# Attention with top-32 keys and a mixture of experts on eight cores: expert parts, norms and gates at new places, unit products between waits, and a reordered last stage

**Profiler page.** How to read it: one execution, slowest core, us unless ns; L and a number is a source line. 1 busy time by engine, 2 the same in 40 slices (tenths; PEclk the granted TensorE clock), 3 DMA queues, 4 the chain that set the end, 5 groups by cost and what they waited for, 6 DMA issues and landing times. The chain is left out here.

```text
span 222.8 us, 5076 instructions; the slowest of 8 cores (220.7 to 222.8 us)
## 1 busy us (share of the span) xinstructions
PE 192.7 (86%) x1447; PEld 162.4 (73%) x1447; DVE 202.2 (91%) x792; ACT 147.0 (66%) x440; POOL 140.4 (63%) x324
## 2 busy tenths in 40 slices
PE   7997999697899999999796896987998987498894
PEld 7876877586678877867575685776897877397793
DVE  4899999996999999999999999999999999962374
ACT  2559787427879877786776658576678595822350
POOL 3687999959855775756844653546849839842200
PEclk9999999859999999999999999999999999759999
DMA  4696000000000000000000000000000000000000
GB/s 123 148 250 215 1 1 3 0 0 3 3 0 0 3 0 3 3 1 3 0 1 0 15 1 0 0 3 1 3 1 1 15 0 0 0 3 0 13 3 13
DMA packets 3702, 4.65 MB, mean 21 GB/s; under 512 B 675, under 2 KB 3263, under 8 KB 3674
## 3 DMA queue, kind: packets, MB, share of 16 engines
q1 hardware_dynamic: 3242, 4.07, 6.7%
q10 hardware_dynamic: 432, 0.26, 0.4%
HBM read 4.06 MB, written 0.26 MB: 19 GB/s over the span
## 5 line engine op out<-in xcount | busy, mean ns | idle before, releaser
L769 DVE MATCH_REPLACE8 WORK<-TOPV,WORK 128x48 f32<-128x48 f32 (+29 forms) x180 | 76.7, 435 | 0.0
L760 DVE MAX8 TOPV<-WORK 128x8 f32<-128x48 f32 (+29 forms) x180 | 70.5, 439 | 0.0
L1255 PE MATMUL pO<-VX,PT 128*128 128x128 f32 x304 | 48.0, 293 | 2.5 <-ACT PT L1005 1.3
L1209 PE MATMUL pS<-KT,QB 128*128 128x128 f32 (+24 forms) x98 | 36.9, 459 | 7.9 <-ACT S L969 6.0
L1255 PEld LDWEIGHTS pO<-VX,PT 128*128 128x128 f32 x304 | 39.5, 195 | 5.6 <-ACT PT L1005 4.6
L985 ACT ACTIVATE SHIFT<-S,NMAX 128x16 f32<-128x16 f32 (+31 forms) x64 | 29.6, 510 | 1.0
L1224 PE MATMUL pT<-w_ident,SHIFT 128*128 128x128 f32 x156 | 29.5, 291 | 0.0
L1005 ACT ACTIVATE PT<-pT 128x128 f32<-128x128 f32 (+3 forms) x64 | 27.3, 433 | 2.2 <-PE pT L1239 2.2
L997 ACT ACTIVATE LEFT<-WORK 128x48 bf16<-128x48 f32 (+29 forms) x60 | 23.1, 429 | 7.3 <-DVE WORK L769 7.2
L760 DVE MAX8 TOPV<-S 128x8 f32<-128x16 f32 (+31 forms) x64 | 25.1, 425 | 0.8 <-ACT S L969 0.6
L769 DVE MATCH_REPLACE8 WORK<-TOPV,S 128x48 f32<-128x48 f32 (+29 forms) x60 | 25.7, 435 | 0.0
(11 more groups left out here) (242 smaller groups left out, 397.6 us busy)
## 6 DMA issues: line engine op xcount, KB each, us to landing
w_w<-in_w SPq DMA_DIRECT2D x3, 832.0 KB
xres<-in_x SPq DMA_DIRECT2D x4, 64.0 KB, 2.6
out<-osum SPq DMA_DIRECT2D x4, 64.0 KB, 1.6
xin<-in_x SPq DMA_DIRECT2D x3, 64.0 KB, 3.2
w_sel<-in_sel SPq DMA_DIRECT2D x1, 175.5 KB
w_wmod_cols<-in_wmod_cols ACTq DMA_DIRECT2D x1, 128.0 KB, 3.5
w_wmod_cols<-in_wmod_cols SPq DMA_DIRECT2D x1, 128.0 KB, 3.2
w_wmod_rows<-in_wmod_rows SPq DMA_DIRECT2D x1, 128.0 KB
```

Of the source, the lines that this page charges most:

```text
L760: dve.max(TOPV[:, slot, k, 8 * r:8 * r + 8], source(st, k, r)).then_inc(s["search"], 1)
L769: dve.match_replace(out=WORK[:, slot, k, 0:n], in_to_replace=TOPV[:, slot, k, 8 * r:8 * r + 8], in_values=source(st, k, r), imm_value=TAKE ...
L1209: pe.matmul(bank[:, 0:wide], QB[:, j, :, :], KT[:, g, 0:wide], start=True, stop=False)
L1255: ins = pe.matmul(raw, PT[:, H % 2, P * c:P * c + P], VX[:, c, k % NG, :], start=c == 0, stop=c == blocks - 1)
```

**Old kernel.**

| what | value |
|---|---|
| time, median of 3 runs | 225.47 us (224.75 to 225.54) |
| the profiled execution's own time | 224.56 us |
| its spans, cores 0 to 7 | 221.5, 222.4, 221.5, 222.3, 222.4, 221.0, 220.7, 222.8 us |
| busy on core 7: PE, DVE, ACT, POOL | 192.7, 202.2, 147.0, 140.4 us |
| core 7, 60 to 190 us: DVE busy, granted TensorE clock | 130.00 us of 130.00, 1.00 |
| core 7, granted clock in 44 to 48 us, in 194 to 198 us | 0.50, 0.50 |
| core 0, granted clock in 190 to 198 us | 0.50 |
| core 5, granted clock in 40 to 60 us, in 192 to 196 us | 1.00, 0.50 |
| idle time of DVE between 30 and 190 us, cores 0 to 7 | 0, 1.3, 0, 1.3, 1.4, 0, 0, 2.1 us |

**Reference program.**

```python
h = layernorm(x) * (1 + ca) + sa
# attention, 16 heads of 8, causal: of each query only the 32 largest scores stay
vals, idx = top_k(scores, 32)
x = x + ga * (softmax(scores kept at idx) @ v @ Wo.T + bo)
h = layernorm(x) * (1 + cb) + sb
# 8 experts (2 taken for each token) and a shared one, hidden size 176
scores = softmax(h @ gate_w.T)
rw = scores at the top 2 of (scores + gate_b), 0 elsewhere
e_i = silu((h @ w1_i + b1_i) * (h @ w3_i + b3_i)) @ w2_i + b2_i
x = x + gb * (sum_i rw_i * e_i + e_shared)
```

**Change tried.** Many entries of PLACED move by some pieces. TensorE gets a new item, `busyN`: N products of the unit matrix with itself into the probabilities' PSUM bank that is free, ahead of the chunks' gather of attention outputs, ahead of chunk 0's norm and, in step 15, between `down` parts. BESIDE puts chunk 0's router maximum after 15 search instructions of step 6 (18 before), and its best two after 23 instructions of step 6 (start of step 7 before). GpSimd takes `router0` ahead of step 5's output normalisation. In the last stage the first product on VectorE stands ahead of the making of the gate matrix `rw`, ScalarE takes the first tanh ahead of the second evacuation and splits the two copies of the gates, `tail_weigh(1)` stands ahead of the third product, and TensorE's second biases come later.

```diff
--- before.py
+++ after.py
@@ -112,46 +112,45 @@
 
 PLACED = {
     "PE": {
-        (3, 1): "bias", (5, 8): "project0", (5, 20): "norm0", (7, 1): "rows0", (7, 9): "up", (7, 15): "up", (8, 0): "up",
-        (8, 5): "up", (8, 15): "down", (8, 19): "down up down up down", (9, 5): "project1", (9, 9): "down up",
-        (9, 10): "norm1", (9, 15): "down", (10, 0): "down up", (10, 5): "up up", (10, 6): "rows1",
-        (10, 19): "down up down up down", (11, 5): "up up down", (11, 19): "down down up up", (12, 5): "down up up down",
-        (12, 19): "down down up down up up", (13, 2): "project2", (13, 5): "down", (13, 7): "norm2",
-        (13, 19): "down down rows2", (14, 2): "up up", (14, 4): "gather12", (14, 5): "up up down", (14, 6): "down",
-        (14, 15): "up up down up up down up up down up", (15, 5): "gather13 down down up down up up", (15, 6): "down",
-        (15, 15): "down up up down up down up down down", (15, 18): "down", (15, 20): "gather14", (16, 1): "down down",
-        (16, 8): "down",
+        (3, 1): "bias", (5, 8): "busy4 project0", (5, 20): "busy2 norm0", (6, 18): "rows0", (7, 0): "up", (7, 15): "up", (8, 0): "up",
+        (8, 5): "up up", (8, 9): "down", (8, 15): "up", (8, 19): "down down up up", (9, 0): "down", (9, 5): "busy3 project1",
+        (9, 11): "norm1", (9, 19): "down", (10, 0): "down down down up", (10, 5): "up up", (10, 6): "rows1",
+        (10, 19): "down up down up down", (11, 5): "up up down", (11, 19): "down up down down up", (12, 5): "up up up down",
+        (12, 15): "down", (12, 19): "down down up down up busy3", (13, 2): "busy3 project2", (13, 5): "down", (13, 7): "norm2",
+        (13, 18): "rows2", (13, 19): "down up up", (14, 4): "gather12", (14, 5): "up up down", (14, 9): "down",
+        (14, 15): "up up down up up down up up down up down", (15, 2): "down", (15, 5): "gather13 up up down up",
+        (15, 6): "down", (15, 9): "down", (15, 15): "down up up down up busy3 down busy3 down busy3 down busy3", (15, 20): "gather14",
+        (16, 2): "down down",
     },
     "ACT": {
-        (2, 20): "bias", (5, 8): "project0 lift0", (5, 9): "square0", (5, 20): "norm0", (6, 0): "router0", (7, 0): "rows0",
-        (7, 9): "linear", (7, 20): "tanh linear", (8, 9): "tanh linear linear", (8, 13): "tanh tanh",
-        (8, 20): "linear linear tanh", (9, 1): "project1", (9, 4): "lift1", (9, 5): "square1", (9, 9): "tanh linear norm1",
-        (9, 10): "tanh", (9, 14): "router1", (9, 20): "linear", (10, 5): "rows1", (10, 9): "tanh linear",
...
+        (2, 20): "bias", (5, 8): "project0 lift0", (5, 9): "square0", (5, 20): "norm0", (5, 22): "router0", (6, 15): "rows0",
+        (7, 9): "linear", (7, 20): "tanh linear linear", (8, 9): "tanh tanh linear", (8, 13): "linear linear tanh",
+        (8, 20): "tanh tanh linear linear", (9, 4): "project1", (9, 5): "lift1", (9, 6): "square1", (9, 9): "tanh tanh",
+        (9, 10): "norm1", (9, 13): "router1", (9, 20): "linear", (10, 5): "rows1", (10, 9): "tanh linear",
...
     },
     "POOL": {
-        (1, 18): "zero1 zero2", (2, 18): "bias zero3", (3, 18): "gates", (4, 18): "attention",
-        (5, 21): "spread2 sel lift0 experts0 root0 experts1", (6, 16): "router0 spread3 pick0", (7, 16): "product",
-        (8, 16): "weigh product weigh product product weigh weigh",
-        (9, 16): "product product weigh lift1 root1 weigh product weigh router1",
+        (1, 18): "zero1 zero2", (2, 18): "bias", (3, 18): "zero3 gates", (4, 18): "attention",
+        (5, 21): "spread2 sel lift0 experts0 root0 experts1 router0", (6, 16): "pick0 spread3", (7, 16): "product",
+        (8, 16): "weigh product product weigh weigh product product product weigh",
+        (9, 16): "weigh weigh product product lift1 root1 weigh weigh router1",
...
-        (12, 16): "product product weigh weigh product product weigh weigh product",
-        (13, 16): "weigh product product lift2 root2 weigh router2 weigh pick2",
+        (12, 16): "product product weigh weigh product weigh product product weigh weigh",
+        (13, 16): "product product weigh weigh lift2 root2 router2 pick2",
...
-        (15, 13): "weigh product product product weigh product weigh weigh weigh product product product weigh weigh weigh product product",
-        (16, 8): "weigh weigh product weigh",
+        (15, 13): "weigh product product product weigh weigh product weigh weigh product product product weigh weigh weigh product product",
+        (16, 8): "weigh weigh",
     },
 }
 
-BESIDE = {6: ((18, 'logits', 0),), 7: ((0, 'route', 0),), 9: ((19, 'logits', 1), (28, 'route', 1)), 13: ((11, 'logits', 2), (17, 'route', 2))}
+BESIDE = {6: ((15, 'logits', 0), (23, 'route', 0)), 9: ((17, 'logits', 1), (28, 'route', 1)), 13: ((10, 'logits', 2), (15, 'route', 2))}
 
 
 def probs_at(st, k):
@@ -846,6 +845,8 @@
                 dve.match_replace(out=rmark[:, :], in_to_replace=rpair[:, :], in_values=rbias[:, :], imm_value=TAKEN)\
                     .then_inc(s["pick"], 1)
                 yield
+                tail_product(0)
+                yield
                 dve.wait_ge(s["pick"], 6 * FINAL + 2)
                 dve.wait_ge(s["rwT_full"], FINAL)
                 dve.wait_ge(s["split"], 4 * NC_)
@@ -939,13 +940,12 @@
 
             in_turn(logits_max(FINAL))
             in_turn(last_routing())
-            tail_product(0)
             tail_silu(0)
             tail_product(1)
             tail_weigh(0, 0, 4)
             tail_silu(1)
+            tail_weigh(1, 4, 8)
             tail_product(2)
-            tail_weigh(1, 4, 8)
             tail_product(3)
             tail_silu(2)
             tail_weigh(2, 8, 10)
@@ -1164,12 +1164,20 @@
                 act.activation(tail_tiles(last_h, *GROUPS[g]), tail_tiles(last_u, *GROUPS[g]), ACT.Tanh, scale=0.5)\
                     .then_inc(s["tail_t"], 1)
 
+            def last_route(copy):
+
+                act.wait_ge(s["rwT_full"], NC_)
+                act.wait_ge(s["y2_full"], FINAL - 1)
+                act.activation(copy[:, FINAL % 2, 0:w], MID[:, 0:w], ACT.Copy).then_inc(s["rwT_done"], 1)
+
+            w = CHUNKS[FINAL][1]
             tail_linear(0)
+            tail_tanh(0)
+            last_route(rwTb)
             tail_linear(1)
-            route_rows(FINAL)
-            tail_tanh(0)
+            tail_tanh(1)
+            last_route(rwT)
             tail_linear(2)
-            tail_tanh(1)
             tail_linear(3)
             tail_tanh(2)
             tail_tanh(3)
@@ -1177,6 +1185,7 @@
         @block.tensor
         def _(pe):
             spare = [1]
+            begun = [0]
 
             def keep_busy(where, c):
 
@@ -1210,8 +1219,15 @@
                 pe.matmul(bank[:, n - QL:n], identb[:, :], cmaskb[:, :], start=False, stop=True)\
                     .then_inc(s["scores"], 1)
 
+            def unit_products(count):
+
+                pe.wait_ge(s["pt_evac"], begun[0])
+                for _ in range(count):
+                    pe.matmul(pT[:, (begun[0] + 1) % 2, 0:P], ident[:, :], ident[:, :], start=True, stop=True)
+
             def scores_transposed(H):
 
+                begun[0] = H
                 st, k = H // TILES, H % TILES
                 after(pe, s["pt_evac"], H - 1)
                 pe.wait_ge(s["shifted"], H + 1)
@@ -1465,6 +1481,8 @@
                         products(i)
                     elif what == "exps":
                         scores_transposed(i)
+                    elif what == "busy":
+                        unit_products(i)
                     elif what == "gather":
                         outputs_transposed(FINAL, i, i)
                     elif what == "values":
@@ -1535,11 +1553,11 @@
             tail_gate(0)
             tail_up(2, 0)
             tail_gate(1)
-            tail_second_biases()
             tail_up(2, 1)
             tail_biases(2)
             tail_up(3, 0)
             tail_up(3, 1)
+            tail_second_biases()
             tail_down(0, 4)
             tail_gate(2)
             tail_down(4, 8)
```

More of the change, by code:

```diff
@@ new lines @@
+        (8, 20): "tanh tanh linear linear", (9, 4): "project1", (9, 5): "lift1", (9, 6): "square1", (9, 9): "tanh tanh",
+        (9, 10): "norm1", (9, 13): "router1", (9, 20): "linear", (10, 5): "rows1", (10, 9): "tanh linear",
+        (10, 13): "linear tanh tanh", (10, 20): "linear linear tanh tanh", (11, 9): "linear linear",
+        (11, 13): "tanh tanh finish0", (11, 20): "linear linear tanh tanh linear", (12, 9): "tanh linear linear",
+        (12, 13): "tanh tanh", (12, 20): "linear linear tanh tanh project2", (13, 0): "lift2", (13, 1): "square2",
@@ L138 @@
+        (13, 5): "norm2", (13, 9): "router2", (13, 14): "rows2", (13, 20): "linear linear tanh tanh",
+        (14, 10): "linear linear tanh tanh linear linear linear tanh linear tanh tanh finish1 linear",
+        (14, 16): "tanh linear linear linear tanh tanh",
+        (15, 10): "tanh tanh linear linear linear tanh linear tanh tanh linear", (15, 21): "tanh tanh",
     },
     "POOL": {
```

(2 more changed lines are left out.)

**Outcome.** The kernel now needs 1.2% less time.

| | before | changed |
|---|---|---|
| median | 225.41 us (224.75 to 225.54, 4 runs) | 222.28 us (222.19 to 223.1, 4 runs) |
| ratio to before, 95% interval | | 0.9878 [0.9863, 0.9893] |
| the profiled execution's own time | 224.56 us | 223.1 us |
| mean granted clock, cores 0 to 7 | 0.954 to 0.985 | 1.00, 1.00, 1.00, 1.00, 1.00, 1.00, 0.999, 0.992 |

The change took 3.13 us off. The profiled execution is the slowest of the four after. Its slowest core, 7, began late: between 20 and 30 us its granted clock is 0.83 and VectorE is busy for 8.96 of the 10 us, where on the other cores it is 1.00 and 9.73 to 9.74 us.

A forecast was written before the change was run, and what follows sets the result against it. Bounds: saturated VectorE from step 1 to the search's end, then the PE, ACT, DVE chain of the last tiles and last stage. Terms 1.2 + 1.2 + 0.2 = 2.6 us, taken as 2.3 off 225.47: 223.2 us, range 221.7 to 225.5.

The forecast's parts named there:

- Chunk 0's router: At chunk 0's router: full-clock gather, earlier maximum, every core waiting some 0.9 us; about 1.2 us gained on the slowest core.
- Behind the search: At the search's end: at full clock the last transposes start some 0.8 us behind the search; 1.2 us gained.
- The last stage: In the last stage: VectorE's waits of 0.75 and 1.03 us partly filled by first product and earlier tanh; 0.2 us kept.
- this counter-move: In the last stage: second evacuation moves back, third tanh starts later, so only 0.2 of 1.78 us is kept.
- The way to a slower kernel: Clock falls anyway, step 15's unit products lengthen the backlog, chunk 0's earlier maximum costs time: 226.4 us; slower given 0.09.
- its own prices of 1 us and 0.9 us: About 1 us for step 15's unit products lengthening the backlog at half clock; 0.9 us for chunk 0's earlier maximum.

**Why the prediction was right.**

The forecast was 223.2 us, within 221.7 to 225.5, faster by three terms on the slowest core: 1.2 us at chunk 0's router, 1.2 us behind the search, 0.2 us in the last stage. The kernel went from 225.41 to 222.28 us. The direction, the mechanism of the first two terms and the range held; each term was mis-sized, and the third was nothing. In what follows, a core's time is counted from its first search instruction over 192 columns (in step 5, near 41 us) to its last copy.

**The main cause** is TensorE's clock, kept by the unit products: products of the unit matrix with itself, whose results nobody reads, put where TensorE would stand idle for GpSimd. With them as the only change the old kernel took 221.10 us, a ratio of 0.9804 [0.9788, 0.9821]; with them taken out of the changed kernel it took 224.21 us. So they are worth 4.4 us in the old order and 1.9 us in the new one. The new places by themselves are the smaller cause: without unit products they took the kernel from 225.47 to 224.21 us (ratio 0.9946 [0.993, 0.9963]), but with unit products they cost 1.2 us. In the trace the granted clock had been 0.50 (1.2 GHz) from 194 to 198 us on core 0, and is 1.00 (2.4 GHz) there now; TensorE had been busy for only 0.79 of the 2 us from 188 to 190 us, where it fell, and is busy for 1.87 us of them now. The Trainium skill ("TensorE: Matmul & The Clock Gate", Part 1) describes a gate that is throttled by default and released by activity, with these two levels; the traces agree on the levels, with stretches at 0.50 and at 1.00 and values between only in slices that hold a step from one to the other.

**Chunk 0's router.** The forecast said that the gather of the attention outputs would take 2.05 us and not 3.78 us on the slowest core, and that asking for the router's maximum three search instructions sooner would make all cores wait 0.9 us. The gather took 2.05 us on all eight cores, and the wait was 1.22 to 1.24 us on seven cores (1.58 us on core 7), where four had waited 1.3 to 2.15 us and four not at all. So of 2.15 us some 0.9 us came back by the seven cores' wait, and 0.57 us by core 7's own, not 1.2.

The step that was mis-sized is when the logits end: the forecast took it over from the kernel before. The missing 0.3 us is on GpSimd. From the first search instruction over 192 columns to GpSimd's output multiplication it was 1.49 to 1.52 us on all cores before, 1.50 to 1.56 us with unit products alone, and 1.85 to 1.87 us in the changed kernel (2.20 us on core 7), and so it stayed, at 1.84 to 1.88 us, in all four variants of the changed kernel. The change moves one of GpSimd's memory fills (`zero3`, 2.4 us) a step later, and where it had stood GpSimd now waits for ScalarE, on core 0 for 0.30 us (first row) and on core 7 for 1.21 us (second row):

```profile
28.50 1.02 POOL L624 TENSOR_TENSOR rsum<-ORAW,minus_one 128x4 f32<-128x4 f32 x1 [0.30 <-ACT ORAW L1010]
29.60 1.02 POOL L624 TENSOR_TENSOR rsum<-ORAW,minus_one 128x4 f32<-128x4 f32 x1 [1.21 <-ACT ORAW L1010]
```

Before, that instruction followed the fill without a wait on any core. From there on GpSimd is busy almost throughout, so the lost time reaches the router. The fill was not put back by itself. Core 7's larger wait goes with its granted clock of 0.83 between 20 and 30 us.

No run shows that this wait buys anything. With unit products alone and the maximum at its old place no core waits, and the kernel is 1.18 us faster than the changed one; the cores' times differ by 1.3 us (176.7 to 175.4 us), of which 1.23 us is that wait. With the maximum put back behind 18 search instructions in the changed kernel the wait fell to 0.30 us, but 0.41 us reappeared at chunk 1's maximum, and the time was 221.94 us, which is not clear of the changed kernel's 222.28 us.

**Behind the search.** The forecast took 1.2 us off the 5.22 us between the search's end and the last reciprocal of the softmax sums on the slowest core, by letting the last transposes start 0.8 us after the search and leaving all that follows as long as it was. The mechanism was right and the size too small: the stretch is 3.29 us on every core, so 1.9 us less on core 7 and 2.7 to 3.2 us less on those that had fallen to the lower clock earlier (6.0 to 6.5 us). What was mis-sized is not the start but what follows it. There are two tiles. The second one's transposes do start 0.72 us after the search's end, near the 0.8 us of the forecast. But with TensorE free the first one's start at 0.06 us already, and its exponential runs beside the second one's transposes: from the start of the second tile's transposes it is 2.57 us to the last reciprocal (199.90 to 202.47 us), where it was 3.16 us from the common start of both tiles' transposes before (200.75 to 203.91 us).

Two things shorten this stretch, and they overlap. With unit products in step 15 alone, the old order gets 3.28 to 3.30 us. With new places and no unit products in step 15 it gets 3.29 to 4.24 us and 223.02 us, though the clock falls on every core between 188 and 192 us: it is back at 1.00 before the search ends on all eight cores (on core 0 within 196 to 198 us, with the search's end at 198.45 us), where before it came back after the search's end on all eight (within 198 to 200 us, with the end at 196.33 us). The low clock under the search did not lengthen the search: from the 192 columns to its end it is 156.82 to 156.84 us there, as on seven cores of the changed kernel. So what costs is the backlog that TensorE still has when the search ends.

**The last stage.** The forecast kept 0.2 us of VectorE's two waits of 0.75 and 1.03 us. From the router's maximum to the last copy it is 11.28 us before and 11.27 us after, and 222.39 us with the old order put back into the changed kernel. The first wait was filled with the first product, which itself waits 0.27 us for TensorE, and the second shrank to 0.60 us; but the third product now stands behind a weighing, and VectorE waits 0.50 us for the third tanh, where before it did not wait:

```profile
216.01 0.69 DVE L930 SCALAR_TENSOR_TENSOR S<-S 128x512 f32<-128x512 f32 x1 [0.50 <-ACT S L1164]
```

That instruction starts 8.24 us after the router's maximum; before it was 8.27 us. The waits ahead of it add up to 1.37 us, against 1.78 us before; the other 0.4 us went into wider spacing between VectorE's instructions, which was not followed up. The forecast had named this counter-move and put it too low.

**The sum.** With the wait that seven cores have, 0.9 + 1.9 + 0.0 = 2.8 us against 2.6 us forecast, of which the forecast kept 2.3 us in case some of the clock should still fall. From the slowest core's time before to that of seven cores after it is 2.9 us (179.56 to 176.7 us), and on core 7 itself 2.5 us (to 177.03 us), against 3.13 us in the medians; the rest lies outside the stretch that is counted and stays open. That the total came so near is in part luck: 0.3 us too much in the first term and 0.2 us in the third stood against 0.7 us too little in the second. The way to a slower kernel, that the clock falls all the same and the unit products lengthen the backlog, did not come about: at 1.00 the 12 products of step 15 fit into waits. The forecast put it at 226.4 us, but its own prices of 1 us and 0.9 us on top of 225.47 us add up to 227.4 us.

**What to carry to other kernels.**

When an engine that is not the bottleneck waits often, look at the granted clock in the stretch ahead of the one where it becomes the bottleneck: a few products whose results are not read, in its waits for others, kept TensorE at full clock there and, as the only change, took 2% off here. An instruction of the saturated engine that reads another engine's late result belongs as late as its own consumers allow: taken three instructions later, the wait was 0.9 us shorter on every core, of which 0.4 us came back at a second such place that the first wait had hidden. Work that is moved away from a place can leave a wait there: without its fill GpSimd stood idle for 0.3 us, and the router came that much later. Try each part of a bundled change alone; here one part by itself was better than the whole, another did nothing, and the new places gained 1.3 us without that part and lost 1.2 us with it.

**What the runs showed of the hardware.**

The granted clock fell without any long idle gap of TensorE: on core 7 before, it was busy for 0.49 of each 2 us from 188 to 192 us, with waits of 1.23, 0.73 and 1.20 us in a row and none longer, and the slice from 192 to 194 us has 0.67, the next 0.50. In the old order eight cores that do the same work fell to the lower clock at different times (on core 0 between 188 and 190 us, on core 7 between 192 and 194 us), and which cores gathered at the lower clock in step 5 differed too; most of the 2.1 us between their spans came from it, as with unit products alone all spans lie within 218.5 to 219.4 us.
